# Layer 2 of a routed feed-forward kernel turned so that its weights are stationary

## What was changed

Layer 2 now holds weights stationary and moves the activations, like layer 1. Its output has places on the partitions and (slot, channel) on the columns, so x, the output and the accumulator are held in that layout, the bias is a value of each partition, and the mixing weight, which now varies along the columns, is written to DRAM once and broadcast to all partitions by a DMA for each slot. A unit of layer 2 makes one finished chunk of 128 places, in a bank of its own, and VectorE weighs and adds each chunk as its unit ends. The groups become 19 of six slots, one of five and three of four: 131 slots. The first two units of layer 2 are interleaved: both run through the first seven activations, then both take the last. The routing arithmetic during the first group moves from VectorE to GpSimd, the splits that GpSimd did in that group move to VectorE, and the scores that choose the experts come from a small matmul on the first channel instead of from logits read back from DRAM. In the convolution the products with the low part of x come last in a group of channels (in the first quad after those of all four groups), and the others wait for the high part alone.

```diff
-SLOTS, FEW = 6, 4
-SIXES, FOURS = 20, 3
-GROUPS = SIXES + FOURS
-NSLOT = SIXES * SLOTS + FOURS * FEW
+SLOTS = 6
+LARGE, SMALL = 19, (5, 4, 4, 4)
+GROUPS = LARGE + len(SMALL)
+NSLOT = LARGE * SLOTS + sum(SMALL)
...
+        gw_park = nc.dram_tensor("gw_park", (E, ROWS, C), f32, kind="Internal").ap()
...
-            def load_acc(g, first=False):
-                for s in range(size(g)):
-                    src = x[ds(row(g, s, B), 1)] if first else out[ds(row(g, s), 1)]
-                    sp.dma_start(acc[C * (s % 2):C * (s % 2) + C, s // 2, :], src.rearrange("b c l -> (b c) l")).then_inc(acc_in, 16)
-
-            def store_acc(g, slots=None, cols=slice(0, D)):
+            def load_acc(g, s, r, first=False):
+
+                src = xt[ds(r, 1)] if first else out[ds(r, 1)]
+                sp.dma_start(acc[:, s, :], src.rearrange("b p n -> (b p) n")).then_inc(acc_in, 16)
+
+            def load_coef(s, e, r):
+
+                sp.dma_start(coef[:, s, :], gw_park[ds(e, 1), ds(r, 1), :].rearrange("e r c -> (e r) c").to_broadcast([P, C])).then_inc(coef_in, 16)
+
...
+                    choose_all()
+                    plan_groups()
+                    plan_slots()
+                    keep_rows()
+                    split_next(1)
+                    split_next(3)
+                    split_next(5)
+                if not first:
+                    pool.wait_ge(parted, g * KC)
...
+                    if first and u == 12:
+                        act.wait_ge(weighed, 1)
+                        act.dma_start(gw_park[:, 0:B, :].rearrange("e r c -> r e c"), wts.rearrange("p (e c) -> p e c", e=E)).then_inc(gw_out, 16)
...
+            def choose_early():
+
+                b = slice(0, EARLY)
+                link(gauge(bank[6], EARLY))
                 link(dve.scalar_tensor_tensor(out=add[b], in0=gate_last[b, :], scalar=ratio[b], in1=gate_bias[b, :], op0=ALU.mult, op1=ALU.add))
...
-            def finish(g, half):
-
-                for t in range(size(g) // 2):
-                    dst = acc[:, t, half * 512:(half + 1) * 512]
-                    dve.scalar_tensor_tensor(out=dst, in0=bank[TT * half + t][:, :], scalar=coef_now[:, t:t + 1], in1=dst,
-                                             op0=ALU.mult, op1=ALU.add).then_inc(acc_done, 1)
...
+            def weigh_chunk(g, c):
+
+                dve.wait_ge(unit_mm, g * UNITS + KC + c + 1)
+                if c == 0:
+                    dve.wait_ge(b2_ready, g + 1)
+                    dve.wait_ge(coef_in, slots_before(g + 1) * 16)
+                n = size(g) * C
+                dve.scalar_tensor_tensor(out=part[:, c % 2, 0:n], in0=bank[c][:, 0:n], scalar=b2_now[:, c:c + 1],
+                                         in1=coef[:, 0:size(g), :].rearrange("p s c -> p (s c)"), op0=ALU.add, op1=ALU.mult).then_inc(parted, 1)
+
+            def add_chunk(g, c):
+
+                dve.wait_ge(parted, g * KC + c + 1)
+                if c == 0:
+                    dve.wait_ge(acc_in, slots_before(g + 1) * 16)
+                at = acc[:, 0:size(g), C * c:C * (c + 1)]
+                dve.tensor_tensor(at, at, part[:, c % 2, 0:size(g) * C].rearrange("p (s c) -> p s c", c=C), ALU.add).then_inc(acc_done, 1)
...
+            TERMS = ((t_hi, x_hi), (t_lo, x_hi), (t_hi, x_lo))
+
+            def conv_terms(q, g, terms):
+
+                for a, b in terms:
+                    for h in range(2):
+                        at = b[:, q % 2, :].rearrange("p (b g u) -> p b g u", b=4, g=CONV_GROUPS)[:, :, g, h:h + BLOCKS]
+                        pe.matmul(bank[g][:, :], a[:, 2 * g + h, :], at, start=(a is t_hi and b is x_hi and h == 0), stop=False)
...
+            def first_conv():
+
+                pe.wait_ge(t_lo_done, 1)
+                pe.wait_ge(x_hi_done, 2)
+                for g in range(CONV_GROUPS):
+                    conv_terms(0, g, TERMS[:2])
+                pe.wait_ge(x_lo_done, 2)
+                for g in range(CONV_GROUPS):
+                    conv_terms(0, g, TERMS[2:])
+                pe.wait_ge(shift_done, 1)
+                pe.wait_ge(pick_done, 1)
+                for g in range(CONV_GROUPS):
+                    conv_shift(0, g)
...
+            def scores(to, n):
+
+                pe.wait_ge(h0_done, n // 4)
+                for k in range(KC):
+                    pe.matmul(to, h0[:, k, 0:n], gate_raw[:, k, :], start=(k == 0), stop=(k == KC - 1))
...
+            def layer_2(g, c, ks):
+
+                n, w = size(g) * C, c % RING
+                for k in ks:
+                    for i, (a, b) in enumerate(((w_hi, act_hi), (w_lo, act_hi), (w_hi, act_lo))):
+                        last = pe.matmul(bank[c][:, 0:n], a[:, w, k * P:(k + 1) * P], b[:, k, 0:n], start=(k + i == 0), stop=(k == KC - 1 and i == 2))
+                return last
 
...
+                pe.wait_ge(w_lo_done, g * UNITS + KC + 1)
+                pe.wait_ge(act_lo_done, g * KC + KC - 2)
+                layer_2(g, 0, range(KC - 2))
+                pe.wait_ge(act_lo_done, g * KC + KC - 1)
+                layer_2(g, 0, range(KC - 2, KC - 1))
+                pe.wait_ge(w_lo_done, g * UNITS + KC + 2)
+                layer_2(g, 1, range(KC - 1))
+                pe.wait_ge(act_lo_done, g * KC + KC)
+                for c in range(2):
+                    layer_2(g, c, range(KC - 1, KC)).then_inc(unit_mm, 1)
...
-                    else:
-                        half, pair, w = (u - 8) // 4, (u - 8) % 4, u % RING
-                        if u in (8, 12) and past(g, 1):
-                            pe.wait_ge(acc_done, tiles_before(g - 1 + half) + tiles_before(g))
-                        if half == 0:
-                            pe.wait_ge(act_lo_done, g * KC + 2 * pair + 2)
-                        for f in range(2):
-                            k = 2 * pair + f
-                            for t in range(size(g) // 2):
-                                for i, (a, b) in enumerate(((act_hi, w_hi), (act_hi, w_lo), (act_lo, w_hi))):
-                                    last = pe.matmul(bank[TT * half + t][:, :], a[:, k, t * P:(t + 1) * P], b[:, w, f * 512:(f + 1) * 512],
-                                                     start=(k + i == 0), stop=(k == KC - 1 and i == 2))
...
-    w2 = a["L0_ffn_w2"].reshape(E, 4, 2, P, 2, 512).transpose(0, 4, 1, 3, 2, 5).reshape(E, KC, P, KC * P)
+    w2 = a["L0_ffn_w2"].reshape(E, KC, P, KC, P).transpose(0, 3, 2, 1, 4).reshape(E, KC, P, KC * P)
+    xt = x.reshape(B, C, KC, P).transpose(0, 3, 2, 1).reshape(B, P, KC * C)
```

More of the change, by code:

```diff
@@ L140, in build @@
         hg_hi, hg_lo = (hg_hi_even, hg_hi_odd[:, :, :]), (hg_lo_even, hg_lo_odd[:, :, :])
+        HOT, ROW, SEL, REST = 1296, 2060, 860, 872
+        r = lambda a, n, rows=B: route[0:rows, a:a + n]
+        lge, exe = [r(64 * e, C) for e in range(E)], [r(192 + 64 * e, C) for e in range(E)]
+        vis, txt, ratio = r(384, 1), r(385, 1), r(386, 1)
+        add, score, best = r(388, E), r(391, E), r(394, 1)
+        top, low, t0, t1 = r(400, C), r(464, C), r(528, C), r(592, C)
+        v0, v1, rd = r(656, C), r(720, C), r(784, C)
+        g10, g20, g21 = r(850, 1), r(851, 1), r(852, 1)
+        wins, sel, first, second, rest_sel = r(856, E), r(SEL, E), r(864, E), r(868, E), r(REST, E)
+        tot, place = r(880, E, P), r(884, E)
+        found, row_of = r(888, E), r(2852, NSLOT - SLOTS, 1)
+        rest = r(1912, E * CUTS, P).rearrange("p (e c) -> p e c", e=E)
+        take = r(1120, (3 * E + len(SMALL)) * CUTS, P).rearrange("p (e c) -> p e c", c=CUTS)
+        cost, pick, top_pick = r(1962, CUTS, P), r(1978, CUTS, P), r(1990, 1, P)
+        fav, lead, is_top, their_slot = r(2020, E, P), r(2023, 1, P), r(2024, E, P), r(2027, 1)
+        own = r(1992, 3 * E + len(SMALL), P)
+        ahead = r(2005, E, P)
+        in_large, start, shift_few, few = r(2008, E), r(2011, E), r(2014, E), r(2017, E)
+        slot = r(904, E)
+        wts = r(912, E * C)
+        hot = [r(HOT + NSLOT * e, NSLOT) for e in range(E)]
+        rows = [r(ROW + NSLOT * e, NSLOT) for e in range(E)]
+        ge0, ge1 = r(1720, LARGE - 1, P), r(1750, LARGE - 1, P)
         zz = sb("zz", [P, 2, N])
@@ L281, in group @@
                         copy_x(len(CONV_COPIES) + len(FIRST_COPIES) + SECOND_COPIES.index(u))
[L282 to L285, removed]
+                    if first and u == 11:
+                        rows_0 = [row(0, s, B) for s in range(SLOTS)]
+                        for par in range(2):
+                            sp.wait_ge(h_out[par], 16 * (QUADS // 2))
+                        for s, r in enumerate(rows_0):
+                            load_acc(0, s, r, first=True)
@@ L286, in group @@
+                    if first and u == 15:
+                        sp.wait_ge(spare_rows, 16 * (2 * SLOTS + 1))
+                        sp.wait_ge(routed, 2)
+                        sp.wait_ge(h_lo_done, SLOTS)
+                        load_h(1)
+                        sp.wait_ge(gw_out, 16)
```

(113 more changed lines are left out.)

490 lines of the change are left out of this document (221 added, 269 removed).

## The computation

```python
h = conv(x) + ctx[:, :, None] + bias[None, :, None]
ratio = mean(|h[:, 19:, :]|) / (mean(|h[:, :19, :]|) + 1e-08)
gate_scores = softmax(concatenate([h, ratio]) @ gate_w + gate_b)
top_val, top_idx = top_k(gate_scores, 2)
top_val = top_val / (sum(top_val) + 1e-08)
pre = einsum('bsd,edf->ebsf', h, w1) + b1[:, None, None, :]
act = stack([tanh(pre[0]), gelu(pre[1]), silu(pre[2])])
expert_out = einsum('ebsf,efd->ebsd', act, w2) + b2[:, None, None, :]
for i in range(2):
    moe_out += top_val[..., i:i + 1] * expert_out[top_idx[:, 0, i], batch]
return x + moe_out
```

## Baseline

| what | before |
|---|---|
| median time | 1653.03 us |
| profiled execution, its own time | 1652.93 us |
| its span | 1651.2 us |
| TensorE (PE) busy | 1623.4 us (98%), 8320 matmuls |
| VectorE (DVE) busy | 1221.7 us (74%) |
| ScalarE (ACT) busy | 984.4 us (60%) |
| GpSimd (POOL) busy | 179.7 us (11%) |
| mean granted TensorE clock | 0.996 |
| chain that ended last | PE 86%, of it layer 2 42% and layer 1 41%; DVE 6%, DMA 3% |

### Its profile

One profiled execution on the slowest core, in us unless ns is written; L12 is line 12 of the kernel. 1 busy time (PEld: TensorE's weight loads), 2 busy tenths in 40 slices (PEclk: granted clock), 3 DMA queues, 4 the chain that ended last, 5 costly groups with the idle time before them and its releaser, 6 DMA issues.

```text
span 1651.2 us, 27445 instructions
## 1 busy us (share of the span) xinstructions
PE 1623.4 (98%) x8320; PEld 1441.0 (87%) x8320; DVE 1221.7 (74%) x1673; ACT 984.4 (60%) x1487; POOL 179.7 (11%) x129
## 2 busy tenths in 40 slices
PE   7999899999999999999999999999999999999998
PEld 5777889989889899898898988989989889898887
DVE  6898788668676686776866867768677686686886
ACT  5767556547556475574664755646557466475664
POOL 7567420000000000000000000000000000000000
PEclk9999999999999999999999999999999999999999
DMA  7977987657466575675765756656557476565865
GB/s 258 381 286 262 335 303 225 192 181 233 164 200 200 185 221 173 196 224 170 207 195 182 229 165 203 200 189 210 177 189 235 161 214 192 184 211 177 267 231 166
DMA packets 110937, 353.83 MB, mean 214 GB/s; under 512 B 14672, under 2 KB 14896, under 8 KB 110640
## 3 DMA queue, kind: packets, MB, share of 16 engines
q1 hardware_dynamic: 109152, 352.24, 66.2%
q10 hardware_dynamic: 1744, 1.10, 0.2%
HBM read 298.67 MB, written 71.40 MB: 224 GB/s over the span
## 4 chain that ended last, share of the span: by engine, by line
PE 86%; DVE 6%; DMA 3%; issue 1%; SPq 1%; ACT 1%; POOL 1%; ACTq 0%; DVEq 0%
PE bank L1038 42%; PE bank L1026 41%; PE bank L935 2%; DMA logits<-logits_park 1%; DVE ht L600 1%; DMA w_raw<-in_w_dram 1%; DVE hg_lo_odd L606 1%; POOL x_lo L334 1%; DVE w_lo L831 1%; DMA h_park<-ht 1%; SPq L195 1%; DVE w_lo L606 0%; PE bank L951 0%; PE bank L940 0%; DMA logits_park<-logit_out 0%
## 5 line engine op out<-in xcount | busy, mean ns | idle before, releaser
L478 ACT ACTIVATE w_hi<-w_raw 128x1024 fp32r<-128x1024 f32 x368 | 390.4, 1062 | 388.2 <-PE bank L1038 352.4
L831 DVE TENSOR_TENSOR w_lo<-w_raw,w_hi 128x1024 fp32r<-128x1024 f32 x360 | 439.1, 1221 | 198.6 <-ACT w_hi L478 198.0
L1026 PE MATMUL bank<-h_hi,w_hi 128*128 128x384 f32 (+1 forms) x1472 | 482.4, 328 | 0.8 <-DVE h_lo L827 0.8
L1026 PE MATMUL bank<-h_hi,w_lo 128*128 128x384 f32 (+1 forms) x1472 | 482.0, 327 | 0.0
L1026 PE MATMUL bank<-h_lo,w_hi 128*128 128x384 f32 (+1 forms) x1472 | 481.9, 327 | 0.0
L1038 PE MATMUL bank<-w_hi,act_hi 128*128 128x512 f32 x1056 | 418.6, 396 | 0.8 <-DVE w_lo L831 0.8
L1038 PE MATMUL bank<-w_hi,act_lo 128*128 128x512 f32 x1056 | 417.9, 396 | 0.0
L1038 PE MATMUL bank<-w_lo,act_hi 128*128 128x512 f32 x1056 | 417.9, 396 | 0.0
L1026 PEld LDWEIGHTS bank<-h_hi,w_hi 128*128 128x128 f32 x1472 | 277.1, 188 | 2.3 <-issue 1.2
L1026 PEld LDWEIGHTS bank<-h_lo,w_hi 128*128 128x128 f32 x1472 | 277.1, 188 | 1.0
L1026 PEld LDWEIGHTS bank<-h_hi,w_lo 128*128 128x128 f32 x1472 | 277.1, 188 | 0.0
(11 more groups left out here) (180 smaller groups left out, 1209.9 us busy)
## 6 DMA issues: line engine op xcount, KB each, us to landing
w_raw<-in_w_dram SPq DMA_DIRECT2D x368, 512.0 KB, 4.1
h_raw<-h_park SPq DMA_DIRECT2D x132, 256.0 KB, 3.0
out_dram<-acc SPq DMA_DIRECT2D x128, 256.0 KB, 2.9
acc<-out_dram SPq DMA_DIRECT2D x126, 256.0 KB, 3.7
x_raw<-in_xs_dram SPq DMA_DIRECT2D x32, 516.0 KB, 8.9
h_park<-ht SPq DMA_DIRECT2D x16, 1024.0 KB, 6.2
h_park<-zeros SPq DMA_DIRECT2D x6, 256.0 KB, 8.4
out_dram<-zeros SPq DMA_DIRECT2D x6, 256.0 KB, 8.6
```

The costliest lines, as they stand in the source:

```text
L478: act.activation(w_hi[:, r, :], w_raw[:, r, :], ACT.Copy).then_inc(w_hi_done, 1)
L831: dve.tensor_tensor(w_lo[:, r, :], w_raw[:, r, :], w_hi[:, r, :].bitcast(f32), ALU.subtract).then_inc(w_lo_done, 1)
L1026: last = pe.matmul(bank[L1_BANK + u % 2][:, 0:size(g) * C], a[:, w, k * P:(k + 1) * P], b[:, 0:size(g), k * C:(k + 1) * C], start=(k + i = ...
```

## Forecast, written ahead of the run

The prediction took TensorE to bound the kernel almost from end to end. Its terms were 1653 - 14.4 (groups) - 4 (start) - 7 (first group) - 3 (early routing) + 2 (VectorE), about 1626 us, range 1613 to 1639 us.

## On the chip

New time over old: 0.9979, so close to no change.

The changed kernel takes 1649.62 us (median of 20 runs, 1647.53 to 1652.65) where the kernel before took 1653.01 us (20 runs); the ratio is 0.9979, with a 95% interval of 0.9972 to 0.9986. That is 3.4 us gained, where 27 were forecast.

The account below looks back on a forecast made before the run.

Parts of the forecast that it names:

- layer 2 turned: In the groups, layer 2 takes layer 1's shape and cost: a six at 66.60 us instead of 66.90.
- a four loses a little by it: In a group of four slots, both layers cost layer 1's 23.03 us: 46.06 us instead of 45.43.
- the slot that goes: Groups of twenty sixes and three fours become nineteen sixes, a five and three fours: nearly all of 14.4 us less.
- The 2 us that were charged for VectorE in the groups: 2 us added because each group needs its last activation soon after layer 1, and the fours are tighter.
- the slower case that the forecast named: TensorE waits 2.5 us heading each layer 2 for the last split activation: 57 us lost, about 1683 us; slower 0.06.
- a convolution that begins on the high part of x: At the kernel's start, the first convolution no longer waits for x's low part on GpSimd: some 4 us back.
- the early routing: In the convolution, routing work done early was to give about 3 us.
- half of the 13.7 us that this group loses: In group 0, routing on GpSimd was to give back 7 us of time lost to routing, logits readback and late loads.

## Review

### Why the prediction was wrong

The change gained 3.4 us where about 27 were forecast (the terms of the forecast add up to 26.4). The main cause: the groups after the first gave 15.6 us, about as forecast, but TensorE came to the second group 9.8 us later than before instead of some 14 us earlier. Two things did that. In the convolution GpSimd's and VectorE's work on SBUF now met in most quads, which made that stage 3.9 us longer; and at the end of the first group TensorE stood still for 10.4 us while VectorE worked off a heap of finished chunks. With the copies of the first channel moved off GpSimd, the first group's mixing weights loaded behind the second group's weights, and six of the first group's eight chunks left out, the kernel took 1629.39 us, 3.4 us above the forecast. That closeness is partly luck. Work is missing there, and the second group began 6.6 us earlier than before, not 14 (229.39 us against 235.99), while the groups behind it gave 17.3 us (1391.75 us against 1409.03) where about 12 were forecast.

**The groups: right.** The forecast was that layer 2 turned costs what layer 1 costs, that a four loses a little by it, and that the groups become 14.4 us shorter, "nearly all of it the slot that goes". By the forecast's own prices the slot is 10.3 us of that (a six at 66.6 us against a five at 56.3), and the turn is the rest. Measured were 33.28 us for either layer of a six, 28.15 us for a layer of the five, 22.62 us for layer 2 of a four (23.03 forecast), and 15.6 us in all from the second group's first matmul to the last, although its first layer lost 2 us. The 2 us that were charged for VectorE in the groups were not spent; in the changed kernel TensorE waited at the head of no layer 2, which also disposes of the slower case that the forecast named.

**The start: half right.** The forecast was 4 us from a convolution that begins on the high part of x. It began at 11.27 us instead of 13.38, 2.1 us earlier. The forecast took off GpSimd's splits, but the convolution also needs the high part of x's second piece, which ScalarE finishes at 11.12 us, since its load lands at 10.05 us (before the change it finished at 10.68).

**The convolution: the sign was wrong.** The forecast was 3 us gained from the early routing. Measured was a convolution 3.9 us longer. The step that failed is that GpSimd was taken to be free: its new copies of h's first channel, from which the routing scores are made, were put at nothing, and 15 copies of 0.23 to 0.24 us and one of 1.2 are short. But a copy waits for VectorE's transposes, and GpSimd's two splits of x behind it then ran over both of VectorE's splits of h instead of one: 24 of 32 took over 2 us, where 14 had. A split that took 1.18 us when nothing met it took 2.8 us. The Trainium skill, on the page "SBUF — State Buffer", section "Who interferes with whom", says that a VectorE instruction with two SBUF inputs contends with a GpSimd instruction that reads SBUF, and that the ports they share are an exclusive lock, where the order of issue decides who is blocked. The trace agrees: in one quad GpSimd's splits end at 51.51 and 54.88 us, and VectorE's, which had begun before that, end 1.08 us after each, which is about what a split takes alone. With the copies on ScalarE alone, in the same order of products, the kernel took 1641.44 us (ratio to the kernel before 0.9940, with an interval of 0.9923 to 0.9956, against 0.9979): about 6.4 us, more than the convolution's own loss, since the low part of h was also ready in time. The 3 us of the early routing were too large as well: without the copies on GpSimd the convolution took 139.9 us, 0.9 us less than before.

**The first group: the sign was wrong.** The forecast was that routing on GpSimd gives half of the 13.7 us that this group loses, 7 us. Measured was a group 8.0 us longer. Even in the kernel that took 1629.39 us the group was only 2.5 us shorter than before (79.37 us against 81.83). Two steps failed.

First, the routing was moved but not made faster. 66 instructions kept GpSimd busy for 31.9 us of 38.9, one behind the other; the table was ready at 209.9 us, and before the change at 211.1. TensorE waited 3.7 us for it, as it had waited 3.5 us for VectorE before. The forecast took GpSimd's time for the routing as its own, but the splits that VectorE took over in exchange run beside it, and the two meet as they do in the convolution: an operation on 64 partitions of three elements took 0.22 us with VectorE idle, and another of the same kind 1.05 us beside VectorE's split. This is read from one trace; no run took the overlap away.

Second, and larger: the forecast priced VectorE's chunks only in the groups where they fit in, and not in the first. (A chunk is a finished block of 128 places of layer 2's output, which VectorE weighs with the mixing weights and adds.) In the first group the mixing weights come late, and the program puts its chunks behind splits for the second group, so VectorE takes seven chunks at the end of the group, about 1.1 us each. Before, the first group's last sums were as late, but they stood in banks of their own. Turned, layer 2 has eight chunks for eight banks, and layer 1 of the next group needs two of them; the last split of h stood among the chunks as well. TensorE stood still for 10.4 us, and then ran the second group's first 4 us at a granted clock of 0.56, which cost 2 us more. The Trainium skill, on the page "TensorE: Matmul & The Clock Gate", section "What's actually happening", says that the clock falls to half when the engine idles. The trace agrees: the granted clock was 0.68 over the 10.4 us of the pause, 0.56 in the 4 us behind it and 1.00 after that; in the kernel that took 1629.39 us the pause was 0.6 us and the clock stayed at 1.00.

That these chunks are the main cause is shown by leaving six of them out: the wait fell to 3.2 us and the kernel took 1643.07 us (ratio 0.9938, with an interval of 0.9921 to 0.9955). Moving them into the next group instead gave nothing (1648.64 us): the wait fell to 4.0 us, but VectorE then needed 4.5 us for units that TensorE does in 4.16, and the later store held up weight loads. So the work itself has to go somewhere it fits, and there is no such place in layer 1.

What stays open: how much the later order of the loads is worth alone (1647.90 us, within the interval of the changed kernel, with the wait at 6.8 us), and how the first group's chunks could be taken in a complete kernel without the wait. The trace shows a place that wasn't tried: the mixing weights had landed by 226.4 us, and VectorE stood idle until 229.31 us, time for two chunks (an estimate, from 1.1 us each).

### What to carry to other kernels

A small operation given to an engine that is off the critical path should be priced by what it waits for and by what then starts behind it: here a copy of 0.23 us set GpSimd's two long splits against both of VectorE's in 11 of 16 quads. Work that is moved to an idle engine can still be held up by the engine it came from: the routing on GpSimd ran beside VectorE's splits, at 0.62 us an operation where they overlapped and 0.27 us where they didn't. When a pipeline's steady state is forecast, forecast its first round by itself: operands that come late there turn work that is hidden elsewhere into a heap, and whether that heap holds up the next round depends on the buffers it keeps. Moving such a heap later helps only if the place it goes to has room.

### What the hardware showed that was not expected

GpSimd took up to 2.19 us for an operation on one element in each of 64 partitions of the routing. That one ran beside three of VectorE's and ended 0.09 us after the last of them; with VectorE idle, operations on 64 partitions of three elements took 0.19 to 0.33 us. In the kernel before it was the other way round: VectorE needed 2.32 us for an operation on 64 partitions of three elements that ran beside one of GpSimd's splits and ended with it, and 0.15 us for most others of that shape. And over the 4 us or so behind a pause of TensorE its granted clock was 0.50 after 11.9 and 6.8 us, 0.56 after 10.4, 0.59 after 4.0, 0.62 after 3.2 and 1.00 after 0.6.
